# GpSimd's drives and products of a selective scan, issued as two 512-column instructions each instead of one of 1024

**Trace summary.** How to read it: one execution, slowest core, us unless ns; L and a number is a source line. 1 busy time by engine, 2 the same in 40 slices (tenths; PEclk the granted TensorE clock), 3 DMA queues, 4 the chain that set the end, 5 groups by cost and what they waited for, 6 DMA issues and landing times. The chain is left out here.

```text
span 879.7 us, 12492 instructions
## 1 busy us (share of the span) xinstructions
PE 683.4 (78%) x4176; PEld 396.3 (45%) x4176; DVE 680.1 (77%) x1598; ACT 344.7 (39%) x839; POOL 495.6 (56%) x338
## 2 busy tenths in 40 slices
PE   7997787578886678876667775688898998998854
PEld 4332322223332233322222221277788888887743
DVE  3425999998999998999979999314566766766756
ACT  2425555334463444553434453223333333333221
POOL 1452999698997898996888997100020320320313
PEclk9999999689998989998979998855555555555555
DMA  8002333133332233332332331000000000000000
GB/s 363 1 6 74 120 106 125 52 108 103 104 118 84 83 97 95 113 108 67 98 99 98 114 102 57 0 1 2 2 3 2 5 5 2 5 5 2 5 4 7
DMA packets 27888, 55.97 MB, mean 64 GB/s; under 512 B 3120, under 2 KB 4272, under 8 KB 27440
## 3 DMA queue, kind: packets, MB, share of 16 engines
q1 hardware_dynamic: 27824, 55.17, 19.5%
HBM read 54.11 MB, written 1.05 MB: 63 GB/s over the span
## 5 line engine op out<-in xcount | busy, mean ns | idle before, releaser
L895 PE MATMUL PS<-hC,cf 128*128 128x512 f32 x512 | 269.5, 654 | 61.0 <-DVE hC L982 47.2
L923 ACT ACTIVATE PS<-dt,Aneg 128x512 f32<-128x512 f32 x256 | 166.5, 683 | 230.9 <-DVE p L992 149.6
L950 POOL TENSOR_TENSOR mid<-dtu,Brow 128x1024 f32<-128x1024 f32 x86 | 207.7, 2425 | 17.2 <-DVE dtu L479 8.5
L992 DVE TENSOR_TENSOR_SCAN p<-PS,mid 128x1024 f32<-128x1024 f32 x86 | 195.4, 2278 | 5.6 <-POOL mid L950 3.6
L895 PEld LDWEIGHTS PS<-hC,cf 128*128 128x128 f32 x512 | 102.5, 208 | 204.3 <-issue 97.3
L1399 PE MATMUL PS<-hp,Wh 128*128 128x8 f16 x2540 | 93.9, 170 | 31.4 <-DVE hp L1475 28.7
L1399 PEld LDWEIGHTS PS<-hp,Wh 128*128 128x128 bf16 x2540 | 85.0, 106 | 52.2 <-DVE hp L1475 47.3
L950 POOL TENSOR_TENSOR ring<-dtu,Brow 128x1024 f32<-128x1024 f32 x42 | 101.7, 2422 | 3.9 <-DVE ring L992 3.6
L992 DVE TENSOR_TENSOR_SCAN ring<-PS,ring 128x1024 f32<-128x1024 f32 x42 | 95.6, 2276 | 1.9 <-POOL ring L950 1.2
L960 POOL TENSOR_TENSOR hC<-p,Crow 128x1024 f32<-128x1024 f32 x33 | 77.9, 2360 | 31.1 <-DVE p L992 30.9
L1434 ACT ACTIVATE gt<-PS 128x32 f32<-128x32 f32 x128 | 25.2, 197 | 128.6 <-PE PS L1399 127.1
(11 more groups left out here) (264 smaller groups left out, 991.9 us busy)
## 6 DMA issues: line engine op xcount, KB each, us to landing
Brow<-rows_bc SPq DMA_DIRECT2D x128, 256.0 KB, 3.2
Crow<-rows_bc SPq DMA_DIRECT2D x48, 256.0 KB, 3.2
p<-pack SPq DMA_DIRECT2D x1, 4133.0 KB, 16.4
cb<-conb SPq DMA_DIRECT2D x1, 1184.0 KB, 18.8
p<-pack SPq DMA_DIRECT2D x1, 1024.0 KB, 7.1
p<-pack SPq DMA_DIRECT2D x1, 528.5 KB, 3.8
rows_bc<-dtr SPq DMA_DIRECT2D x4, 128.0 KB, 3.2
y<-res SPq DMA_DIRECT2D x8, 64.0 KB, 1.6
```

What stands on the lines that cost most here:

```text
L895: eng.matmul(PS[:, YB[h], :], ident, hC[g % RING][:, h, :], start=False, stop=(n == NS - 1), skip_group_check=True).then_inc(s_y, 1)
L923: eng.activation(PS[:, AB[g % 2] + h, :], dt_[:, c % 2, h, :], ACT.Exp, scale=Aneg[:, c % 2, n + h * NS:n + h * NS + 1]).then_inc(s_da, 1)
L950: eng.tensor_tensor(dBu[g % RING], dtu[:, c % 2, :, :], Brow[:, g % 4, :].unsqueeze(1).to_broadcast([128, 2, HALF]), ALU.mult)\
L992: eng.tensor_tensor_scan(flat(hst[g % RING]), flat(a), flat(dBu[g % RING]), 0.0, ALU.mult, ALU.add)\
```

**Timings so far.**

| what | value |
|---|---|
| time, median of 3 runs | 877.48 us |
| the profiled execution's own time | 881.44 us |
| its span | 879.7 us |
| GpSimd drives (L950), 128x1024 | 128, of 2425 and 2422 ns in the mean, 309.4 us in all |
| GpSimd products (L960), 128x1024 | 48, of 2360 and 2354 ns in the mean, 113.2 us in all |
| VectorE scans (L992), 128x1024 | 128, of 2278 and 2276 ns in the mean, 291.0 us in all |
| VectorE products (L982), 128x1024 | 80, of about 1193 ns |
| GpSimd products of 128x128 in the last stage (L1336) | 24, of 453 ns in the mean |
| idle of GpSimd ahead of its drives, 60 to 545 us | 17.2 + 3.9 us |
| idle of GpSimd ahead of its products, 60 to 545 us | 22.8 + 11.3 us |
| idle of VectorE ahead of its scans, 60 to 545 us | 5.6 + 1.9 us |
| busy in the stretch from 180 to 290 us | VectorE 106.58, GpSimd 97.46, TensorE 81.96, ScalarE 51.78 us of 110 |
| busy in the stretch from 545 to 879 us | VectorE 202.89, GpSimd 54.39, TensorE 272.74, ScalarE 101.34 us of 334 |

**Task.**

```python
def step(h, ins):
    dt_t, B_t, C_t, u_t = ins
    dA = jnp.exp(dt_t[..., None] * A)                                 # A: 256 x 32
    h = dA * h + (dt_t * u_t)[..., None] * B_t[:, None, :]            # h: 8 x 256 x 32
    y = jnp.einsum('bdn,bn->bd', h, C_t)
    return (h, y)
_, ys = jax.lax.scan(step, h0, xs)                                    # 128 tokens
```

**Patch.** Each drive and each product of GpSimd becomes two instructions of 512 columns, one for each half `h`. Both raise the semaphore, so each wait on `s_dbu` and `s_hp` counts two where it counted one. The waits ahead of a drive and of a product are unchanged, and stand ahead of the first half.

```diff
                 if g in lent:
-                    eng.wait_ge(s_hp, q)
+                    eng.wait_ge(s_hp, 2 * q)
...
-                    pos(eng, s_dbu, g - 3)
+                    pos(eng, s_dbu, 2 * (g - 3))
...
-                        pos(eng, s_hp, j - 1)
+                        pos(eng, s_hp, 2 * (j - 1))
...
                     pos(eng, s_h, g - 2)
-                    eng.tensor_tensor(dBu[g % RING], dtu[:, c % 2, :, :],
-                                      Brow[:, g % 4, :].unsqueeze(1).to_broadcast([128, 2, HALF]), ALU.mult)\
-                       .then_inc(s_dbu, 1)
+                    for h in range(2):
+                        eng.tensor_tensor(dBu[g % RING][:, h, :], dtu[:, c % 2, h, :], Brow[:, g % 4, :], ALU.mult)\
+                           .then_inc(s_dbu, 1)
...
-                    eng.tensor_tensor(hC[g % RING], hst[g % RING],
-                                      Crow[:, j % 2, :].unsqueeze(1).to_broadcast([128, 2, HALF]), ALU.mult)\
-                       .then_inc(s_hp, 1)
+                    for h in range(2):
+                        eng.tensor_tensor(hC[g % RING][:, h, :], hst[g % RING][:, h, :], Crow[:, j % 2, :], ALU.mult)\
+                           .then_inc(s_hp, 1)
...
-                    eng.wait_ge(s_dbu, g + 1)
+                    eng.wait_ge(s_dbu, 2 * g + 2)
```

**Predicted.** The prediction took VectorE to bound the scan stage, with part of its busy time spent waiting for GpSimd. It summed 877.5 - 18 + 7 = 866 us, range 849 to 885.

**After the run.** The kernel now needs 0.63% more time.

The changed kernel takes 884.78 us (median of 11 runs, 882.97 to 885.53) beside 879.18 us for the kernel before (11 runs). The ratio is 1.0063, with a 95% interval of 1.0047 to 1.0079: about 0.6% slower, and each of its runs was longer than the longest one before (882.28 us). The profiled execution took 884.45 us, with a span of 882.7 us. The last scan ends at 556.45 us in it, and at 553.13 us in the profile before; what follows takes 326.2 and 326.5 us. So the loss lies in the scan stage.

A forecast was written before the change was run, and what follows sets the result against it.

The forecast's parts named there:

- 18 and 7 us had been forecast: Scan stage: 18 us off VectorE from halved waits, about 7 us of that lost to GpSimd's additional instructions.
- VectorE loses time by waiting for GpSimd's current instruction, and halves shorten that: Scan stage: VectorE side instructions wait for GpSimd's current instruction; halves should roughly halve the wait, taking 18 us off.
- the forecast 36 us: Excess of VectorE's 512-column side instructions over 0.67 us in four groups: 8 x 1.82 + 8 x 0.99 + 8 x 0.78 + 7 x 0.98.
- the 0.67 us that was put in for it: Undisturbed time of a 512-column VectorE side instruction reading two SBUF tiles, taken from L471.
- the forecast 18 us: Time to come off VectorE in the scan stage if its waits for GpSimd roughly halve.
- A pair of 512-column instructions takes 2.31 us, plus 0 to 0.1: GpSimd's drives and products: two of 1.155 us, plus 0 to 0.1 us a pair, up to 18 us in all.
- path to a slower kernel: GpSimd's larger fixed cost, 176 x 0.16 = 28 us, with VectorE waiting for both halves: 888 us; slower overall given 0.24.
- GpSimd's idle time takes the price in, but for 7 us: Most of up to 18 us extra fits into GpSimd's 55 us idle ahead of drives and products; about 7 us lost.
- The rival path: Larger fixed cost, VectorE waiting for both halves: 28 us on GpSimd, about 11 beyond slack, 888 us; slower overall given 0.24.
- VectorE bounds the stage: Scan stage, about 83 to 545 us: VectorE is the bound, busy 106.58 us of 110 from 180 to 290 us.

**Why the prediction was wrong.**

The main cause: cutting 176 GpSimd instructions in two costs about 0.15 us for each pair, 26 us in all, and GpSimd's idle time took in only about 6 us of it. In the profiles GpSimd's busy time in the scan stage rose by 28.0 us (422.6 to 450.6). With the cost taken away (two halves of 476 columns, a pair 2.31 us from start to start, which leaves out 7% of the columns) the kernel took 865.14 us; with it 884.78 us; the kernel before took 879.2 to 879.4 us. So a gain of 14.3 us and a loss of 19.6 us stand behind the 5.6 us, where 18 and 7 us had been forecast.

- **VectorE loses time by waiting for GpSimd's current instruction, and halves shorten that: right for the short waits only.** VectorE's elementwise side instructions of 512 columns in the scan stage lost 30.7 us before in waits of up to 3 us each, and 12.0 us in the changed kernel; with parts of 896 and 128 columns it was 22.8 us. A group with two SBUF inputs (L475) went from 1658 to 852 ns in the mean. The page "SBUF — State Buffer" of the Trainium skill, section "Who interferes with whom", says that a VectorE instruction with two SBUF inputs contends with a GpSimd instruction that reads SBUF; the trace agrees: L475, with two such inputs, took 0.69 us ahead of GpSimd's first drive and up to 2.02 us beside its drives. But L462, the largest term of the forecast 36 us, reads one SBUF tile and takes 0.42 us undisturbed, not the 0.67 us that was put in for it, and 12.7 us of its excess are three long waits, which ended only when GpSimd had run out of work. That the gain without the cost, 14.3 us, came near the forecast 18 us is in part luck: with the 476-column halves the short waits fell by 22.7 us, far more than by half, and the long ones rose by 6.8 us (18.4 to 25.2).
- **A pair of 512-column instructions takes 2.31 us, plus 0 to 0.1: wrong.** It takes 2.46 us (270.36 to 272.82 us in the trace after). The 1.155 us for a half had been read from a single GpSimd instruction of another line (L610), whose second input is bf16; the 512-column drives take at least 1.25 us and follow each other at 1.23 us. Two points on one line give the price: one whole drive every 2.31 us and one half every 1.23 us are 2.11 ns a column and 0.15 us for each instruction, and parts of 896 and 128 columns, at 2.04 and 0.42 us, lie on the same line. The 0.16 us that the prediction had in its path to a slower kernel, from a 128-column product of 453 ns, was the better reading. The Trainium skill, "GPSIMD Engine Reference", section "Elementwise — side-by-side cycle accounting", gives about 2.6 cycles an element for `tensor_tensor`; at the 1.2 GHz that the section uses, an estimate from it is 2.17 ns a column, close to the 2.11 of the trace.
- **GpSimd's idle time takes the price in, but for 7 us: wrong, and this is the larger miss.** 176 pairs at 0.15 us are 26 us, and between the 476-column halves and the real ones the kernel lost 884.78 - 865.14 = 19.6 us. The same idle time had been spent twice. If the stage gets shorter by 14 to 18 us and GpSimd's work stays, that comes out of GpSimd's idle time first; only what is then left can hide an additional cost. The idle time was 63.5 us before and 45.7 us with the 476-column halves, so the shorter stage had taken 17.8 us of it; with the real halves it was 40.1 us, so just 5.6 us of the price went in there. It did not go lower in good part because GpSimd idles behind each long wait of VectorE, for a scan that VectorE could not issue: 3.29 us behind the instruction of 6.33 us, 24.0 us behind the six together; 8.5 us more are its wait for the first input.
- **The rival path, a fixed cost with VectorE waiting for both halves, 888 us: the price was right, the second half only in places.** Six side instructions were held past several halves, 34.4 us in all (before: four, 18.4 us). Making GpSimd wait ahead of these places, which removed nearly all of them, gave 9.7 us in the changed kernel and 8.8 us in the kernel before, so they explain about 1 us of the difference of the two. That 884.78 us lies near the 888 us is in part luck too: the rival had no gain in it, and a smaller loss.
- **VectorE bounds the stage: half right.** Its 106.58 us of 110 held waiting time that only exists because GpSimd is busy. In the changed kernel its side instructions took 79.1 us where they had taken 81.8, and its idle time ahead of scans went from 7.5 to 15.3 us instead: the stage did not get shorter with them. Nor does GpSimd alone set the end, as freeing VectorE of the long waits shortened both kernels by about 9 us with the same work on GpSimd. The two hold each other up.

What stays open: why a side instruction is let in at the next end in one place and held past five ends in another. Ahead of the ten long waits of the two kernels GpSimd had run without a gap for 18 to 79 us, but ahead of a short one for up to 30 us, so the length of its run alone does not tell, and no run took that apart. Nor did any run test what a shorter part is worth with the long waits unchanged.

**What to carry to other kernels.**

When two engines hold each other up, the busy time of the one that waits is partly the other one's work; add up the work of both before deciding which bounds the stage. Idle time on the second engine is one budget: what the stage is to get shorter and what the change adds to that engine both come out of it. Take the price of a smaller instruction from two shapes of the same operation with the same input types, as starts that follow each other, not from one row of another line.

**What the runs showed of the hardware.**

- GpSimd's product of two f32 inputs costs 0.15 us for each instruction and 2.11 ns a column: from start to start 2.31 us at 1024 columns, 2.04 at 896, 1.23 at 512, 0.42 at 128, and 2.31 for two of 476.
- A VectorE instruction can be held past many GpSimd instructions: L462 took 6.33 us instead of 0.42, past five ends. All ten such waits in the kernel before and the changed one lasted until GpSimd ran out of work, though others got in at the next end with GpSimd's following instruction right behind it (L479 at 292.23 us of the trace before). One semaphore wait ahead of GpSimd's next drive brought the group's mean from 2702 to 889 ns. The kernel before, with whole instructions and three such waits in a pass, was the fastest complete kernel here, at 870.62 us.
